# Rows of B and C for two scan chunks in one transfer, and all slots in a new order

## The diff under test

One transfer now brings the rows of two chunks, four states: 32 transfers of 512 KB in pieces of 4 KB, where there were 64 of 256 KB. The four chunk buffers of B become two double ones, each with one semaphore, and so do those of C. A double buffer is refilled when both of its chunks are through. The strings of all five engines are new. Of the strings only the first line of one is shown.

```diff
 MERGE = {
...
     "sync": (
-        "0000001001001010111001111000011010100001001000000100110011110101100100011001110001011101111011111000"
+        "0001001100011001000001100001001100100100010001110111001011110101000110001001010011010001011111010010"
...
@@ -331,6 +331,7 @@
         self.x2, self.ynT = self.x1, res[:, T:2 * T]
         self.crow = [buf.rearrange("p (j t) -> p j t", j=2)
                      for buf in (res[:, 0:T], res[:, T:2 * T], tmp[:, 2 * T:3 * T], tmp[:, 3 * T:4 * T])]
+        self.crow_pairs = [buf.rearrange("p (j t) -> p j t", j=4) for buf in (res[:, 0:2 * T], tmp[:, 2 * T:4 * T])]
         self.mx, self.recip = sb("mx", [P, NT, HG, 2, 4]), sb("recip", [P, 2, H // 2])
         self.st, self.mv = sb("st", [P, NT, 6]), sb("mv", [P, NT, 2])
         self.ve, self.rstd = sb("ve", [P, 2, NT]), sb("rstd", [P, 2, NT])
@@ -404,7 +405,7 @@
         self.exp_ready = signal("exp_ready")
         self.conv_ready, self.u_ready = signal("conv_ready"), signal("u_ready")
         self.dbc_out = signal("dbc_out")
-        self.b_in, self.c_in = ([signal(f"{n}_in{b}") for b in range(ROW_BUFS)] for n in "bc")
+        self.b_in, self.c_in = ([signal(f"{n}_in{b}") for b in range(ROW_BUFS // 2)] for n in "bc")
         self.spa_ready, self.spw_ready, self.spl_ready = signal("spa_ready"), signal("spw_ready"), signal("spl_ready")
         self.dt_ready, self.dtu_ready, self.starts_zero = signal("dt_ready"), signal("dtu_ready"), signal("starts_zero")
         self.lg1_ready, self.g1_ready, self.halved = signal("lg1_ready"), signal("g1_ready"), signal("halved")
@@ -536,10 +537,12 @@
 
                 seq, g = chunks[c]
                 if c >= ROW_BUFS:
-                    sp.wait_ge(*my.dbr.filled(chunks[c - ROW_BUFS]))
-                sp.dma_start(my.brow[:, c % ROW_BUFS, :, :],
-                             my.bc_dram[seq, 2 * g:2 * g + 2, :].unsqueeze(0).to_broadcast([P, 2, S]))\
-                  .then_inc(my.b_in[c % ROW_BUFS].sem, 16)
+                    for two in range(2):
+                        sp.wait_ge(*my.dbr.filled(chunks[c - ROW_BUFS + two]))
+                at = c % ROW_BUFS
+                sp.dma_start(my.brow[:, at:at + 2, :, :].rearrange("p b j t -> p (b j) t"),
+                             my.bc_dram[seq, 2 * g:2 * g + 4, :].unsqueeze(0).to_broadcast([P, 4, S]))\
+                  .then_inc(my.b_in[at // 2].sem, 16)
 
             def c_rows(my, c):
 
@@ -547,25 +550,28 @@
                 if c == 0:
                     sp.wait_ge(*my.base_ready.at(1))
                 if c >= ROW_BUFS:
-                    for j in range(2):
-                        sp.wait_ge(*my.times_done((*chunks[c - ROW_BUFS], j)))
-                sp.dma_start(my.crow[c % ROW_BUFS],
-                             my.bc_dram[seq, NS + 2 * g:NS + 2 * g + 2, :].unsqueeze(0).to_broadcast([P, 2, S]))\
-                  .then_inc(my.c_in[c % ROW_BUFS].sem, 16)
+                    for two in range(2):
+                        for j in range(2):
+                            sp.wait_ge(*my.times_done((*chunks[c - ROW_BUFS + two], j)))
+                at = c % ROW_BUFS
+                sp.dma_start(my.crow_pairs[at // 2],
+                             my.bc_dram[seq, NS + 2 * g:NS + 2 * g + 4, :].unsqueeze(0).to_broadcast([P, 4, S]))\
+                  .then_inc(my.c_in[at // 2].sem, 16)
 
             def dbc(my):
                 sp.wait_ge(*my.bb.released("dbc"))
                 sp.dma_start(my.bc_dram.rearrange("s n t -> n s t"),
                              my.dtin[0:2 * NS, :].rearrange("n (s t) -> n s t", s=NSEQ)).then_inc(my.dbc_out.sem, 16)
                 sp.wait_ge(*my.dbc_out.at(16))
-                for c in range(ROW_BUFS):
+                for c in range(0, ROW_BUFS, 2):
                     b_rows(my, c)
                     c_rows(my, c)
 
             def chunk(my, c, j):
-                if j == 1 and c + ROW_BUFS < len(chunks):
-                    b_rows(my, c + ROW_BUFS)
-                    c_rows(my, c + ROW_BUFS)
+                ahead = c - 1 + ROW_BUFS
+                if (c % 2, j) == (1, 1) and ahead < len(chunks):
+                    b_rows(my, ahead)
+                    c_rows(my, ahead)
 
             def store(my):
                 sp.wait_ge(*my.summed.at(1))
@@ -1216,7 +1222,7 @@
 
                 use = (*chunks[c], j)
                 if j == 0:
-                    dve.wait_ge(*my.c_in[c % ROW_BUFS].at(16 * (c // ROW_BUFS + 1)))
+                    dve.wait_ge(*my.c_in[c % ROW_BUFS // 2].at(16 * (c // ROW_BUFS + 1)))
                 dve.wait_ge(*my.hsr.emptied(use))
                 dve.wait_ge(*my.dar.released(use))
                 V.tensor_tensor(my.hsr.buf(use).rearrange("p (d t) -> p d t", d=ND),
@@ -1759,7 +1765,7 @@
                 seq = use[0]
                 if c == 0:
                     pool.wait_ge(*my.dtu_ready.at(1))
-                pool.wait_ge(*my.b_in[c % ROW_BUFS].at(16 * (c // ROW_BUFS + 1)))
+                pool.wait_ge(*my.b_in[c % ROW_BUFS // 2].at(16 * (c // ROW_BUFS + 1)))
                 if c >= 2:
                     pool.wait_ge(*my.dar.released((*chunks[c - 2], 1)))
                 G(my.dbr.buf(use).rearrange("p (j d t) -> p j d t", j=2, d=ND),
@@ -1772,7 +1778,7 @@
                 use = (*chunks[c], j)
                 if by_pool(use):
                     pool.wait_ge(*my.dar.released(use))
-                    pool.wait_ge(*my.c_in[c % ROW_BUFS].at(16 * (c // ROW_BUFS + 1)))
+                    pool.wait_ge(*my.c_in[c % ROW_BUFS // 2].at(16 * (c // ROW_BUFS + 1)))
                     pool.wait_ge(*my.hsr.emptied(use))
                     G(my.hsr.buf(use).rearrange("p (d t) -> p d t", d=ND),
                       my.pool_states[c // 2 % 2].rearrange("p (d t) -> p d t", d=ND),
```

More of the change, by code:

```diff
@@ L197 @@
     "sync": (
-        "0000001001001010111001111000011010100001001000000100110011110101100100011001110001011101111011111000"
-        "1011101100000100110000111001111010111010111001110010111000010011011011001000000001011101110000101010"
-        "0010100111100010011111100010110001101100010001111100000011111111001101001101110100110110101010001011"
-        "11111111010000000110001"
+        "0001001100011001000001100001001100100100010001110111001011110101000110001001010011010001011111010010"
+        "1100101110101001010101011110000011000111110111011011100000010101011111101001110110101010000010110100"
@@ L202 @@
+        "1010001011100111101010001011010111111010011100101000110111010110010101111010110100011111100010101000"
+        "00100010001011001001011"
     ),
     "tensor": (
-        "0001011001000010100000101010101010010101001011001000100100101000101010100110111011011011011010101101"
-        "1011010001010101010110101010110100111001010110111000101111000111111001001111001010001111001001011100"
-        "0000011011100111100011000110110001111111010011011101101110010110010101000100000011010001000001011111"
@@ L207 @@
-        "11111110000000000101110"
+        "1000001011010000100000101010101010010101001011000101010001001001001010100110111011011011011010111011"
+        "0011010001010100110110101100101011011001001111011010100100100100010110110111111001011001110011110101"
+        "0000110010011001000101100011011110101101101010111111110001010000111101100000001010110001000001011110"
+        "01111001111000000101110"
     ),
     "vector": (
-        "0001110001000001001000001111001010010101001001000111000011100000101001011101110101111011010010111000"
@@ L211 @@
-        "1100110101001110011010100101011001110110101000101010110000110101101111010100010101101101001001010111"
-        "1010110100101010101010001010111110101010111100101010101111010100101110010100001010101001100000011111"
-        "11111110000000000110101"
+        "0011001001000001000100011011010010100101010001010010110100000011001001110111010011111111000011011101"
+        "1010000110011001110100100011011011110100011001100010110000101010101011110100101010111101010100101110"
+        "1010110100011110010101000101111010101010111110100101011110101010100110100100001010101001100000011110"
@@ L214 @@
+        "01111001111000000110110"
     ),
     "scalar": (
[L216 to L219, removed]
+        "1000001110000100000101010100100101010010101101000110100000101010000111000111010111110011010011111100"
@@ L220 @@
+        "1011100001001011010100111010101011011001110100110000010110010110100101110100110001011100100101101111"
+        "0111101010111000110001100010001111010101110111001101011111010111001010100001000010101010000001011110"
+        "01111001111000000111001"
     ),
     "gpsimd": (
-        "0000000000001011000001001000000001011100110101000011110110110111011101111101011001111011010101010111"
-        "0001110101111000010010100001110110011100101001001101001101100010110100010110111011001011001010001010"
@@ L224 @@
-        "1101101011010101100001011010101110011001011101001011101111100100001001110010100100101110000010011111"
-        "11011111010000000010101"
```

(4 more changed lines are left out.)

## The computation

```python
u = silu(conv(u)); dbc = einsum('bld,rd->blr', u, W_x)
dt_in, Bm, Cm = dbc[..., :DTR], dbc[..., DTR:DTR+16], dbc[..., DTR+16:]
dt = softplus(einsum('blr,dr->bld', dt_in, W_dt) + dt_bias)
dA  = exp(dt[..., None] * A)                       # A = -exp(A_log)
dBu = dt[..., None] * Bm[:, :, None, :] * u[..., None]
h = dA_t * h + dBu_t                                # scan over 256 steps, 256 channels x 16 states
y = sum_n(h * C) + u * D
y = y * silu(z); out = x + y @ W_out.T
# ahead of it: multi-head attention twice, 8 experts with top 2; behind it: 16 experts with top 4
```

## Baseline

| what | before |
|---|---|
| time, median of 3 runs | 546.1 us |
| profiled execution, its own time | 544.82 us |
| its span on the slowest core | 542.8 us |
| spans of the 8 cores | 531.2 to 542.8 us |
| TensorE busy | 425.5 us (78%) |
| VectorE busy | 382.1 us (70%) |
| ScalarE busy | 289.9 us (53%) |
| GpSimd busy | 157.7 us (29%) |
| moved by DMA | 28.70 MB, mean 53 GB/s |
| B transfers | 32, 256 KB each, 6.7 us to landing |
| C transfers | 32, 256 KB each, 6.9 and 6.5 us to landing |

### One profiled run, no edit

One profiled execution on the slowest core, in us unless ns is written; L12 is line 12 of the kernel. 1 busy time (PEld: TensorE's weight loads), 2 busy tenths in 40 slices (PEclk: granted clock), 3 DMA queues, 4 the chain that ended last, 5 costly groups with the idle time before them and its releaser, 6 DMA issues.

```text
span 542.8 us, 7384 instructions; the slowest of 8 cores (531.2 to 542.8 us)
## 1 busy us (share of the span) xinstructions
PE 425.5 (78%) x2456; PEld 275.7 (51%) x2456; DVE 382.1 (70%) x896; ACT 289.9 (53%) x576; POOL 157.7 (29%) x91
## 2 busy tenths in 40 slices
PE   2778978778778888899996538576867879999983
PEld 1234655455535566798862113122322456888872
DVE  6797735456745722455675799799998875888884
ACT  6214554555543465635356575445554143989883
POOL 5004000103300001010202345998978200132235
PEclk9897999899989999999997566689978976999998
DMA  5062800030005000000006062876862000000001
GB/s 132 3 177 44 241 12 0 2 60 1 1 2 136 1 1 2 1 1 2 1 1 140 26 154 58 166 214 147 172 118 56 2 0 0 2 0 2 1 1 39
DMA packets 19012, 28.70 MB, mean 53 GB/s; under 512 B 1736, under 2 KB 9184, under 8 KB 18848
## 3 DMA queue, kind: packets, MB, share of 16 engines
q1 hardware_dynamic: 18976, 28.25, 22.6%
HBM read 24.31 MB, written 0.66 MB: 46 GB/s over the span
## 4 chain that ended last, share of the span: by engine, by line
PE 40%; DVE 19%; ACT 15%; issue 13%; POOL 10%; DMA 3%; POOLq 0%; SPq 0%; DVEq 0%; ACTq 0%
POOL sb_stack L1765 6%; DVE sb_mx L1030 4%; PE ps_wide L690 3%; PE ps_am L708 3%; PE ps_wide L619 2%; ACT sb_stack L1632 2%; PE ps_bb L793 2%; PE ps_am L793 2%; ACT sb_tmp L1510 2%; ACT sb_stack L1648 2%; PE ps_wide L857 2%; POOL sb_stack L1777 2%; PE ps_wide L692 2%; PE ps_wide L836 2%; DVE ps_wide L1212 1%
## 5 line engine op out<-in xcount | busy, mean ns | idle before, releaser
L836 PE MATMUL ps_wide<-sb_stack,sb_first 128*128 128x512 f32 x128 | 75.1, 727 | 32.7 <-DVE sb_stack L1222 26.8
L1765 POOL TENSOR_TENSOR sb_stack<-sb_stack 128x1024 f32<-128x1024 f32 x32 | 74.6, 2351 | 32.0 <-DVE sb_stack L1230 22.6
L836 PEld LDWEIGHTS ps_wide<-sb_stack,sb_first 128*128 128x128 f32 x128 | 26.7, 226 | 78.6 <-DVE sb_stack L1222 44.7
L1510 ACT ACTIVATE sb_tmp<-ps_wide 128x384 f32<-128x384 f32 x92 | 42.9, 490 | 41.3 <-PE ps_wide L694 27.3
L690 PE MATMUL ps_wide<-sb_masks 128*128 128x256 bf16 x128 | 36.7, 287 | 11.6 <-ACT sb_tmp L1510 8.3
L1725 POOL TENSOR_TENSOR sb_turned<-sb_turned,sb_stack 128x512 f32<-128x512 f32 x16 | 23.2, 1447 | 77.7 <-ACT sb_stack L1648 77.7
L1212 DVE TENSOR_TENSOR_SCAN ps_wide<-ps_am,sb_stack 128x512 f32<-128x512 f32 x32 | 38.4, 1216 | 9.1 <-issue 4.4
L1604 ACT ACTIVATE ps_am<-sb_tmp,sb_rest 128x255 f32<-128x255 f32 x64 | 27.4, 464 | 29.2 <-DVE ps_wide L1212 28.7
L1754 POOL TENSOR_TENSOR sb_rstd<-sb_ve,sb_minus_half 128x4 f32<-128x4 f32 (+1 forms) x10 | 13.0, 1299 | 100.0 <-DVE sb_ve L1328 91.0
L1604 ACT ACTIVATE ps_bb<-sb_tmp,sb_rest 128x255 f32<-128x255 f32 x64 | 27.7, 465 | 24.0 <-DVE ps_wide L1212 12.1
L1030 DVE TENSOR_REDUCE sb_mx<-ps_wide 128x2 f32<-128x512 f32 (+1 forms) x48 | 30.8, 682 | 12.9 <-PE ps_wide L667 12.8
(11 more groups left out here) (240 smaller groups left out, 1172.8 us busy)
## 6 DMA issues: line engine op xcount, KB each, us to landing
sb_stack<-bc_scratch SPq DMA_DIRECT2D x32, 256.0 KB, 6.7
sb_res<-bc_scratch SPq DMA_DIRECT2D x16, 256.0 KB, 6.9
sb_tmp<-bc_scratch SPq DMA_DIRECT2D x16, 256.0 KB, 6.5
sb_k_masked<-sb_tmp SPq DMA_DIRECT2D x32, 96.0 KB
sb_gu_raw<-in_gate_up SPq DMA_DIRECT2D x2, 1024.0 KB, 9.0
sb_w_raw<-in_w SPq DMA_DIRECT2D x1, 1024.0 KB, 8.0
sb_attn<-in_attn SPq DMA_DIRECT2D x1, 704.5 KB, 6.8
sb_rest<-in_rest SPq DMA_DIRECT2D x1, 524.5 KB, 5.3
```

The costliest lines, as they stand in the source:

```text
L836: mm(my.wide.buf(("y", chunks[c][0])), ident[:, :], my.hsr.buf(use), start=False, stop=(use[1:] == (NCH - 1, 1)), skip_group_check=True).t ...
L1510: A(my.pr.buf(use), my.wide.buf(use)[:, 0:PROB], ACT.Exp, scale=SCALE).then_inc(my.wide.sem_free(use), 1)
L1765: G(my.dbr.buf(use).rearrange("p (j d t) -> p j d t", j=2, d=ND), my.brow[:, c % ROW_BUFS, :, :].unsqueeze(2).to_broadcast([P, 2, ND, S]), ...
```

## Forecast, written ahead of the run

The prediction took VectorE to set the scan stage's pace, GpSimd following. To 546 us it added 5 us of stall and 1 us for the larger first transfer, minus 3 us for smoother transfers and new order: 549 us, range 541 to 558.

## Measured

Change in run time: -0.82%.

| what | before | after |
|---|---|---|
| time, median of 7 runs each | 546.1 us | 542.04 us |
| lowest | 543.28 us | 540.2 us |
| profiled execution, its own time | 544.82 us | 541.39 us |
| its span on the slowest core | 542.8 us | 539.3 us |
| spans of the 8 cores | 531.2 to 542.8 us | 531.3 to 539.3 us |

The ratio of after to before is 0.9918 (95% interval 0.9891 to 0.9944): the kernel is 0.8% faster, where 549 us had been forecast. Some executions of every kernel run slower, with a lower clock on one die (one of the seven before took 561.28 us), and all ratios here leave them out. VectorE and GpSimd have the same work to within 1.1 us; what went is idle time in the scan stage.

What follows compares the result with a forecast made beforehand.

Steps and rivals of the forecast that it cites:

- 5 us of stall: Scan stage: up to 2 us of stall in some of a pair's six B refills, counted as 5 us lost.
- 1 us for a larger first transfer: Start of the scan stage: the larger first row transfer was to add 1 us.
- minus 3 us for smoother transfers and the new order: Scan stage: smoother transfers and the new order were to take 3 us off.
- VectorE sets the pace: Scan stage, about 310 to 410 us: VectorE busy 16.25 to 19.90 of every 20 us from 320 to 400 us.
- fewer and larger transfers have little to win: Row transfers in the scan stage: about 7 us at most, if half of 8.1 us and 5.83 us went.
- 512 KB land after 9 to 12 us: Row transfers: estimated time to landing at 512 KB, against a 6.6 us median at 256 KB; less if larger pieces move faster.
- 3.5 + 10 + 2.34 us against 14 us: B refill: queue wait, landing and lead before its scan, about 16 us, against 14 us for two chunks of each pair.
- The loss of lead: Row buffers in the scan stage: refill two chunks (14 us) ahead of use, instead of three (21 us).
- 5.83 us of a first transfer: Row transfers: 5.83 us of a first transfer said to lie on the chain that sets the end.
- The way to the other side: Scan stage: larger pieces move faster, waits and transfer share fall, VectorE's 340 to 360 us gaps close; about 540 us; faster 0.28.

## Afterwards

### Why the kernel became faster, and where the prediction failed

The forecast was 549 us (541 to 558), slower; the kernel took 542.04 us, ratio 0.9918 (0.9891 to 0.9944), so it became faster. The main cause is the order of the refills in the one DMA queue that serves both pairs. Before, pair 0's first refill of B and C stood behind pair 1's, whose C part could not go before 330.05 us. So pair 0's B rows, whose buffer was free from about 308.5 us, were asked for at 330.42 and landed at about 340.05, and GpSimd stood idle for 5.11 us and behind it VectorE, the engine that sets this stage's pace, for 3.22 us. With that one swap made in the old kernel and nothing else, it took 543.08 us (546.89 for the old kernel on the same chip, ratio 0.9938). With pair 1's first refill put back to the front in a kernel that had the new order and the old transfer size, it took 553.29 us (548.41 for the old kernel on that chip, ratio 1.0084; without the change 0.9928).

The scan stage, from VectorE's first scan to its last, shows the parts that the times don't resolve. Its median over the cores was 114.7 us before, 112.6 with the first swap alone, 111.15 with the whole new queue order, 110.65 with the new order of the compute engines as well, all with 256 KB transfers, and 110.7 with the 512 KB transfers besides. So 3.5 of the 4.0 us are the order of the queue, about half a microsecond is the order of the compute engines, and nothing that shows is the size of the transfers. Each of these medians is of one profiled execution, so the half microsecond is no more than a hint. Stage and time also move together only roughly: with the first swap alone the stage fell by 2.1 us and the time by 3.8 us, so that both fell by 4 us in the changed kernel is in part chance.

The forecast was a sum of three terms: 5 us of stall, 1 us for a larger first transfer, minus 3 us for smoother transfers and the new order. Point by point:

- That VectorE sets the pace, and that neither it nor GpSimd gets less work, was right: VectorE's busy time is 382.1 and 381.5 us, and the gain is idle time of VectorE, mostly in the stretch from 340 to 360 us (16.25 to 19.99 us busy).
- That fewer and larger transfers have little to win was right about the transfers. With the new order and 64 transfers of 256 KB the stage is 110.65 us as well, and with each large transfer issued as two of 256 KB the ratio is 0.9927 against 0.9918. The Trainium skill, page "DMA: Bandwidth & Descriptors", section "Rules for kernel authors", advises to coalesce many small transfers and says that it is under 64 KB that one mostly pays overhead. No run here read rows in transfers that small; at 256 KB there was nothing left to win. But the prediction weighed the waits on rows, 8.1 us on the profiled core, only against the size of the transfers, with half of them as the most that could go. After the change, with its new order, 0.8 us were left on one core and nothing on the others.
- The step that failed is the 5 us of stall. A buffer was to be refilled three chunks (21 us) ahead before and two (14 us) afterwards, and only afterwards a B refill was to stand some 3.5 us behind the other pair's wait for its C buffer. That charged the wait in the shared queue to the new kernel alone. The old queue had the long waits of this kind. On the profiled core before, a B refill had 23.4 us (median) from the release of its buffer to its first use, but 11.6 us of them went by before its issue, and for pair 0's first refill 22 us (308.5 to 330.42), so it came 5.11 us late. After, the lead is shorter as forecast, 15.5 us, but only 2.4 us of it go by before the issue. Eleven of twelve B refills on the profiled core were there in time, and one was waited for by 0.77 us; on the other seven cores none was late. Which refill stands first is in the changed string of digits, and the prediction took that string into a small term.
- That 512 KB land after 9 to 12 us was a little too long for B: the median of the 16 B transfers was 8.4 us, of the refills 5.1 to 10.5 us. The C transfers took 6.1 and 6.5 us. The forecast's sum 3.5 + 10 + 2.34 us against 14 us becomes 2.4 + 8.4 us against 15.5 us, where the 2.34 us of dt*B*u itself no longer count, as the lead is taken up to its start. That leaves some 4.7 us to spare.
- The loss of lead that was forecast is real where the order of the compute engines does not suit it: with the larger transfers and the new queue order, but the old compute order, GpSimd waited up to 4.4 us for rows, and the stage was 111.55 us, 0.4 us longer than with 256 KB transfers (one execution of each).
- That 5.83 us of a first transfer lie on the chain that sets the end, and that the larger one costs 1 us, was not borne out: GpSimd's first dt*B*u of pair 1 waited for VectorE in both kernels (7.33 us before, 7.48 us after), not for the transfer, which had landed six microseconds earlier. The stage began at about 309 us (median of the cores 308.7 before, 309.3 after, 309.0 with the transfers split), which tells nothing that is not the spread of the cores.
- The minus 3 us for smoother transfers and the new order was about the right size, as the whole change came to minus 4.06 us; it was outweighed in the sum by 6 us that did not come.
- The way to the other side that the prediction named (about 540 us; it gave 0.28 to "faster") was in part what happened: the 8.1 us of waits fell, and the gaps of VectorE from 340 to 360 us closed. Its other half did not happen: the DMA engines' busy share from 310 to 410 us was 0.48 to 0.67 by core before and 0.52 to 0.69 after, at 146 to 148 and 144 to 148 GB/s.

The change of transfers and strings was thus two things in one, and the gain belongs to the strings. What the larger transfers would do with the old queue order stays open.

### What to carry to other kernels

Where one in-order queue serves several independent streams, the lead of a prefetch isn't the number of buffers: it is the time from the issue to the use, and an issue stands behind every wait ahead of it. Put the transfer whose buffer is free first, ahead of one that must wait, and read the issue times in the queue's timeline beside the time at which the buffer came free. The Trainium skill, page "DMA: Bandwidth & Descriptors", section "Rules for kernel authors", says to issue the DMA early and to wait late. The trace agrees: in the old kernel the rows asked for at 330.42 us came 5.11 us late, and in the new one the same rows asked for at 313.68 us came in time. When a change of mechanism arrives with a new order of the work, run each alone: here the order of the queue alone took 3.5 of the 4.0 us off the stage.

### What the runs showed of the hardware

- The cost of an issue on the DMA queue isn't fixed. Most took 0.32 to 0.43 us, but in the burst of before, of whose 256 KB transfers the first eight went from 330.05 to 339.39 us, those from the fifth on took 1.93, 3.54, 1.84 and 2.60 us. Each went out only when the one ahead of it had, so those behind went out later as well. With 512 KB transfers the longest issues on the profiled core were 1.26 us (B) and 1.41 us (C).
- Before, waits for rows differed from core to core in one execution, 2.1 to 8.1 us with the same program and inputs of the same shape, and the slowest core is what counts. Taking the wait away also took the spread away (stages of 112.3 to 117.3 us, then 110.5 to 111.1).
- Behind the scan stage the granted clock from 420 to 470 us differs by core in both kernels, and the rest of the program with it. Two cores of the kernel after:

```profile
core 0: us, PE busy (x) PEld busy (x) DVE busy (x) ACT busy (x) POOL busy (x), PEclk, DMA share, GB/s
420.00:470.00 50.00, 44.70 (x196) 34.46 (x196) 36.64 (x129) 22.38 (x44) 6.16 (x5) 0.75 0.00 1
...
core 2: us, PE busy (x) PEld busy (x) DVE busy (x) ACT busy (x) POOL busy (x), PEclk, DMA share, GB/s
420.00:470.00 50.00, 42.37 (x232) 33.17 (x231) 41.29 (x142) 29.81 (x62) 7.82 (x7) 0.97 0.00 1
```

Core 0 needed 119.2 us from its last scan's start to the end, core 2 needed 112.4 us, a difference larger than the whole gain of the change. The mean granted clock was 0.75 and 0.97 of 2.4 GHz there; before, it was 0.80 to 0.97 by core. That the clock makes the whole difference was not tried, nor what decides which core gets which.
